# Reading all adapter numbers and all labels in front, in a two-layer adapter FFN

## The diff under test

All eight adapter numbers are read ahead of the first chunk (EARLY is 8 instead of 4), and the second read is gone. GpSimd reads all eight labels at once, ahead of its wait for the first three batches, instead of one ahead of each load.

```diff
-    EARLY = 4
+    EARLY = B
...
                 load_chunk(n, adapter if kind == "w0" else None)
-                if n == STAGES - 1:
-                    adapters += read_adapters(EARLY, B)
...
+            label_of = nc.values_load_multi_w_load_instructions(
+                labels[0:1, 0:B], engines=[mybir.EngineType.Pool],
+                skip_runtime_bounds_check_because="each is checked by s_assert_within ahead of its first use")[1]
             pool.wait_ge(a_done, CHUNKS * DIRECT)
             for h in range(HALVES):
                 for b in range(HB * h, HB * (h + 1)):
-                    label = pool.value_load(labels[0:1, b:b + 1], min_val=0, max_val=N_LABEL - 1)
+                    label = nc.s_assert_within(label_of[b], 0, N_LABEL - 1)
                     pool.dma_start(lora_a_sb[:, b, :, :],
                                    lora_a[bass.ds(label, 1)].rearrange("a p k r -> (a p) k r"))\
                         .then_inc(lora_a_in[b], 16)
```

## What the kernel has to compute

```python
# x (8, 128, 512) f32, itok_B_0_15 (8,), itok_B_0_4 (8,)
def L0_cond(x, adapter_ids, weight):            # weight (16, 512, 512)
    return jnp.einsum('bsi,boi->bso', x, weight[adapter_ids])
def L0_ffn(x, weight, scale_inv, bias):         # blockwise scaled 512x512
    return jnp.einsum('bsi,oi->bso', x, dequant(weight, scale_inv)) + bias
def L1_cond(x, weight, bias, lora_A, lora_B, labeler_index):   # lora_A (5, 512, 32)
    base = jnp.einsum('bsi,oi->bso', x, weight) + bias
    ax = jnp.einsum('bsi,bir->bsr', x, lora_A[labeler_index])
    return base + 0.5 * jnp.einsum('bsr,or->bso', ax, lora_B)
def L1_ffn(x, W_org, lora_down, lora_up, lora_keys, Wq):
    base = jnp.einsum('bsi,oi->bso', x, W_org)
    q = jnp.einsum('bi,ki->bk', x.mean(axis=1), Wq)
    coeffs = softmax(jnp.einsum('bk,ek->be', q, lora_keys) / sqrt(128))
    h = jnp.einsum('bsi,eir->bser', x, lora_down)
    return base + jnp.einsum('be,bser,ero->bso', coeffs, h, lora_up)
x = x + L0_ffn(L0_cond(x, itok_B_0_15, ...), ...)
x = x + L1_ffn(L1_cond(x, ..., itok_B_0_4), ...)
```

## The kernel as it stood

| what | us |
|---|---|
| median of three runs | 149.10 |
| lowest and highest of them | 149.07, 149.42 |
| the profiled execution's own time | 149.45 |
| its span in the trace | 147.8 |
| TensorE busy | 142.7 (97% of the span) |
| VectorE busy | 114.4 (77%) |
| ScalarE busy | 76.4 (52%) |
| GpSimd busy | 26.0 (18%) |

### Profiler output for the unedited kernel

How to read it: one execution, slowest core, us unless ns; L and a number is a source line. 1 busy time by engine, 2 the same in 40 slices (tenths; PEclk the granted TensorE clock), 3 DMA queues, 4 the chain that set the end, 5 groups by cost and what they waited for, 6 DMA issues and landing times.

```text
span 147.8 us, 2146 instructions
## 1 busy us (share of the span) xinstructions
PE 142.7 (97%) x734; PEld 118.5 (80%) x734; DVE 114.4 (77%) x164; ACT 76.4 (52%) x118; POOL 26.0 (18%) x40
## 2 busy tenths in 40 slices
PE   5899999999999999999999999999999999999992
PEld 2299999889888888788888788877888888888882
DVE  1001699879998794499999966979999999699753
ACT  2001469597697963654577856329596445800000
POOL 2000001116224000000000000004984259000000
DMA  2799999999986500000000000000999999962145
GB/s 74 243 340 420 408 408 402 396 401 403 325 339 184 218 1 4 0 0 0 0 0 0 4 0 0 0 0 0 129 132 134 144 160 177 184 151 78 62 151 213
DMA packets 12507, 23.23 MB, mean 157 GB/s; under 512 B 1616, under 2 KB 5968, under 8 KB 12496
## 3 DMA queue, kind: packets, MB, share of 16 engines
q1 hardware_dynamic: 6048, 17.57, 31.9%
q0 software_dynamic: 5872, 5.25, 23.8%
q10 hardware_dynamic: 576, 0.27, 0.7%
HBM read 16.79 MB, written 2.10 MB: 128 GB/s over the span
## 4 chain that ended last, share of the span: by engine, by line
PE 87%; DMA 6%; SPq 4%; issue 1%; DVE 0%
PE bank L1110 27%; PE bank L1112 26%; PE bank L1111 26%; DMA staged<-w 6%; PE bank L1217 3%; SPq L358 2%; PE bank L1158 2%; PE bank L1142 1%; PE bank L1231 1%; SPq L363 1%; PE bank L1314 1%; SPq L353 0%; PE bank L1327 0%; SPq L371 0%; DVE staged L957 0%
## 5 line engine op out<-in xcount | busy, mean ns | idle before, releaser
L413 POOL DMA_DIRECT2D staged<-x x8 | 10.4, 1583 | 55.2 <-ACT staged L553 55.0
L707 DVE TENSOR_TENSOR y_lo<-bank,y_hi 128x512 fp32r<-128x512 f32 x8 | 5.5, 687 | 17.2 <-ACT y_hi L466 17.2
L1110 PE MATMUL bank<-y_hi,wd_hi 128*128 128x256 f32 (+1 forms) x52 | 17.2, 330 | 0.0
L1111 PE MATMUL bank<-y_lo,wd_hi 128*128 128x256 f32 (+1 forms) x52 | 16.8, 324 | 0.0
L1112 PE MATMUL bank<-y_hi,wd_lo 128*128 128x256 f32 (+1 forms) x52 | 16.8, 324 | 0.0
L1142 PEld LDWEIGHTS bank<-x,staged 128*128 128x128 f32 x96 | 10.9, 192 | 2.6 <-issue 2.6
L1110 PE MATMUL bank<-x1s_hi,w_hi 128*128 128x512 f32 x32 | 12.6, 394 | 0.0
L1112 PE MATMUL bank<-x1s_hi,w_lo 128*128 128x512 f32 x32 | 12.5, 391 | 0.0
L1111 PE MATMUL bank<-x1s_lo,w_hi 128*128 128x512 f32 x32 | 12.5, 390 | 0.0
L1142 PE MATMUL bank<-x,staged 128*128 128x128 f32 x96 | 11.4, 277 | 0.8 <-DMA staged<-w 0.7
L553 ACT ACTIVATE staged<-bank 128x512 f32<-128x512 f32 x16 | 9.2, 591 | 4.9 <-PE bank L1112 4.9
(11 more groups left out here) (166 smaller groups left out, 380.7 us busy)
## 6 DMA issues: line engine op xcount, KB each, us to landing
staged<-w SPq DMA_DIRECT2D x18, 512.0 KB, 9.2
staged<-x POOLq DMA_DIRECT2D x8, 256.0 KB, 8.1
staged<-staged POOLq DMA_DIRECT2D x8, 256.0 KB, 5.3
x<-xT SPq DMA_DIRECT2D x7, 256.0 KB, 7.1
out<-staged SPq DMA_DIRECT2D x7, 256.0 KB, 2.0
staged<-wd SPq DMA_DIRECT2D x2, 512.0 KB, 9.6
staged<-worg SPq DMA_DIRECT2D x2, 512.0 KB, 9.0
staged<-down SPq DMA_DIRECT2D x2, 512.0 KB, 8.7
```

Of the source, the lines that this page charges most:

```text
L413: pool.dma_start(by_batch(total[h][m]), half_x1(h, m), accum_op=ALU.add).then_inc(added[h][m], 16)
L707: return nc.vector.tensor_tensor(out_lo, value, f32(hi), ALU.subtract)
L1110: nc.tensor.matmul(acc, s_hi, m_hi, start=first, stop=False, skip_group_check=on_top)
L1111: nc.tensor.matmul(acc, s_hi, m_lo, start=False, stop=False, skip_group_check=on_top)
```

## Expected

The first weight chunk's landing plus TensorE's own work was taken to bound the kernel: 149.1 + 0.1 (longer read) + 0.1 (late chunks) - up to 0.17 (chunk wait) gave about 149.2 us, range 148.7 to 150.1 us.

## Measured

Change in run time: +1.9%.

The kernel takes 152.12 us after the change (151.52 to 152.39 in five runs) against 149.10 us before; the ratio on record is 1.0186, 95% interval 1.0155 to 1.0216 (the two medians alone give 1.020). One of five runs of the kernel before took 152.36 us, in a slower state that some runs fall into, and the ratios leave such runs out. The profiled execution took 151.52 us, its span is 149.9 us against 147.8 us.

A forecast was written before the change was run, and what follows sets the result against it.

The forecast's parts named there:

- both were taken for about 0.1 us: Two added terms: 0.1 us for eight values in SyncE's one load, perhaps 0.1 us for chunks late behind GpSimd's loads.
- The end is set by when the first chunk lands plus TensorE's own work: TensorE from 7.53 us: hardly stops, waiting only 0.17 us more up to 17.21 us; later SyncE or GpSimd work matters only through late chunks.
- the exception: Weight stream: later SyncE or GpSimd work counts only if it makes a chunk late; perhaps 0.1 us.
- the sum: Whole kernel: 149.1 + 0.1 + 0.1 minus up to 0.17 us of chunk wait, about 149.2 us.
- SyncE's removed second read, 4.9 us, brings nothing: SyncE at 8.5 us: about 4.9 us removed, counted as 0 because TensorE does not wait for the next chunks.
- eight chunks called in flight: Weight stream at SyncE's second read, 8.5 us: eight chunks and three blocks of x already in flight, so no gain.
- A load is mostly latency, and eight values add 0.1 us to it: SyncE's first read: pointer 0.86 us, four values 0.85 us, so eight in one load add an estimated 0.1 us.
- The slower side: SyncE's first read made as two value loads: another 0.85 us ahead of the first chunk, 149.95 us; slower by over 0.3%: 0.28.
- The loads of lora_a come closer together: GpSimd: gaps of 3.58 and 2.14 us close; nothing on TensorE waits, no gain, chunk lateness perhaps 0.1 us.

## Looking back

### Why the prediction was wrong

The main cause of the measured 152.12 us is two delays, one from each half of the change, and both were taken for about 0.1 us. SyncE's read of all eight adapter numbers holds back the first weight chunk by 1.14 us: with this half alone, the labels read as before, the kernel took 151.10 us. The labels read in front let GpSimd issue its loads as a burst into the full weight stream: with this half alone, the adapter numbers read four and four, it took 150.52 us, and with the same labels read in front but the loads spread out again 149.27 us, the time before. The two excesses, 1.33% (0.91 to 1.76) and 0.90% (0.69 to 1.11), add to 2.2%, which within these intervals agrees with the 1.86% (1.55 to 2.16) of the whole change; whether a part is the same time lost once is not shown. With two more matmuls of zeros ahead of the first chunk, which kept the clock up in the traces, the whole change took 151.71 us and the SyncE half alone 150.84 us.

- *The end is set by when the first chunk lands plus TensorE's own work, and by nothing later unless it makes a chunk late.* Right in its first part for the SyncE half: the chunk was asked for 1.14 us later and the first real matmul started 1.09 us later. With the GpSimd half alone the first chunk was asked for at 3.12 us as before and the kernel was still slower, 150.52 us: there the exception came true, which the sum priced at 0.1 us.
- *SyncE's removed second read, 4.9 us, brings nothing.* Right, though of the eight chunks called in flight at its start the first had landed, as TensorE started at 7.53 us. The load of x for batch 3 went out at 9.92 us instead of 13.80 us and its first w0 chunk at 12.38 us instead of 14.33 us, but with the SyncE half of the change alone the kernel was only slower.
- *A load is mostly latency, and eight values add 0.1 us to it.* Wrong, and the first step that failed. The load took 1.99 us instead of 0.85 us, in each of four traces within 0.03 us, also without GpSimd's read of the labels in front beside it. The inference came from the pointer's load and the load of four values taking 0.86 and 0.85 us; the pointer's row does not say how much it loads. The Trainium skill, "Runtime: NRT & Kernel Launch", section "Instruction fetch mechanics", gives about 200 ns for each register loaded from HBM; by that an estimate for eight is 1.6 us. The traces agree for four (0.85 us, against 0.8 us by this figure), less well for eight (1.99 us), and not for six (2.47 us) nor for GpSimd's load of eight labels (0.94 to 0.97 us).
- *The slower side comes from a read made as two value loads, 149.95 us.* The place was right, the mechanism and the size were not: it stayed one load, and the delay was 1.14 us instead of 0.85 us. This side named only half of the loss.
- *The loads of lora_a come closer together, nothing on TensorE waits for them, a little lateness of chunks, 0.1 us.* Wrong, the second step that failed. It is true that TensorE does not wait for lora_a. But GpSimd's loads share the DMA engines with chunks of w0: with the GpSimd half alone a chunk for batch 6 took 14.16 us to land, ScalarE waited 1.53 us for the one ahead of it, and TensorE lost 0.96 us waiting for the copy of y that came behind it. The Trainium skill, "DMA: Bandwidth & Descriptors", section "Issuing engines are not separate DMA queues", says that transfers started by different engines run on the same 16 DMA engines and interleave. The trace agrees: a chunk asked for by SyncE took 14.16 us beside GpSimd's burst, and its counterpart before, without the burst, about 12 us at most. An absence of waits of TensorE before was read as slack; ScalarE's wait of 0.16 us for a batch 4 chunk was a sign that this one came just in time.
- *Nothing was said of the clock.* After the change TensorE sat idle for 2.46 us ahead of its first real matmul and the granted clock fell to 0.50 until nearly 12 us; the fp32 matmuls of the first three batches ended 0.65 us later than in a kernel with the whole change and two more matmuls of zeros ahead of them, whose clock stayed at 1.00. But that kernel still took 151.71 us: TensorE, no longer late itself, then waited 0.86 us for the late copy of y. In the trace of the whole change the fall of the clock hides the cost of the burst: TensorE came to this step at 43.59 us, when the copy of y was just done, and waited for nothing.

Open is what sets the length of a register read, which of the burst's loads make the chunk late (those of lora_a, of lora_b or the rest), and why one run with the SyncE half alone and two more matmuls of zeros took 152.14 us at a mean clock of 1.00, where the other three took 150.57 to 150.94 us.

### What to carry to other kernels

Register values that the first transfer doesn't need should not be read ahead of it: the first chunk's issue moves by the whole read, and here four more numbers cost 1.1 us there, while TensorE waited for nothing behind the read they replaced. A slow scalar read between two transfers can be a useful brake, as the reads between the loads of lora_a were: when it is taken out, ask which stream the loads behind it will run into, and pace them by the consumer's progress if the DMA engines are full. When a longer idle time and a fallen clock appear in the trace, take them away alone before blaming them: a delay can hide a wait that comes back when it is removed.

### What the runs showed of the hardware

- A load of adapter numbers into SyncE's registers at 1.75 to 1.90 us took 0.71 to 0.86 us for four values, 2.47 us for six and 1.99 to 2.02 us for eight. GpSimd's load of eight labels at 2.6 us took 0.94 to 0.97 us, less than half of SyncE's.
- Under the weight stream the same pointer load of SyncE that takes 0.86 us in front took 3.52 us in the kernel before, and 2.49 to 3.50 us in three other traces.
- The DMA engines can be full and move much less: from 28 to 30 us, with the burst of GpSimd's loads, a share of 1.05 went with 273 GB/s, and before, from 38 to 40 us, 1.06 went with 297 GB/s, where the stream otherwise moves about 400. Both stretches begin between 4 and 5 us behind the first load of lora_b.
